# Score order in a TensorE attention loop: both scores of a cycle ahead of the values

**Profiler page.** How to read it: one execution, slowest core, us unless ns; L and a number is a source line. 1 busy time by engine, 2 the same in 40 slices (tenths; PEclk the granted TensorE clock), 3 DMA queues, 4 the chain that set the end, 5 groups by cost and what they waited for, 6 DMA issues and landing times.

```text
span 1833.6 us, 34603 instructions; the slowest of 8 cores (1819.8 to 1833.6 us)
## 1 busy us (share of the span) xinstructions
PE 1631.4 (89%) x12315; PEld 594.0 (32%) x12380; DVE 777.2 (42%) x1000; ACT 1390.0 (76%) x1568; POOL 230.7 (13%) x335
## 2 busy tenths in 40 slices
PE   3777699995678987799999999999999999999988
PEld 1333345541123422222223422224322234222233
DVE  3416678744785768833112222123231213312233
ACT  2435578746788699899997699996799986899930
POOL 1110111120011001111211021120011210021011
PEclk9887899997899999999999999999899999999999
DMA  8943355368666555721200021030011210320037
GB/s 175 249 163 150 126 196 189 123 211 275 187 174 199 152 199 163 224 64 43 81 30 30 24 57 44 30 84 33 26 34 41 77 34 1 64 64 30 24 126 259
DMA packets 58605, 204.18 MB, mean 111 GB/s; under 512 B 8388, under 2 KB 14532, under 8 KB 56648
## 3 DMA queue, kind: packets, MB, share of 16 engines
q1 hardware_dynamic: 31384, 122.25, 21.2%
q0 software_dynamic: 27056, 79.71, 15.1%
HBM read 159.99 MB, written 41.94 MB: 110 GB/s over the span
## 4 chain that ended last, share of the span: by engine, by line
PE 70%; ACT 9%; DMA 7%; DVE 7%; issue 5%; SPq 0%; ACTq 0%; DVEq 0%; POOL 0%; POOLq 0%
PE pw L1237 14%; PE pw L1145 13%; PE pw L1221 12%; PE pw L1166 12%; ACT PTW L693 7%; PE pw L1175 5%; DMA twb<-wupT 4%; PE pw L1095 4%; PE pw L1083 3%; PE pw L1256 3%; PE pw L1071 3%; PE pt L1053 2%; DMA q_sc<-kst 2%; DVE stat L758 1%; ACT nbuf L597 1%
## 5 line engine op out<-in xcount | busy, mean ns | idle before, releaser
L693 ACT ACTIVATE PTW<-pw 128x1024 bf16<-128x1024 f32 x1024 | 1014.1, 1023 | 92.8 <-PE pw L1147 55.4
L1145 PE MATMUL pw<-attnT,ktg 64*128 64x512 bf16 x1024 | 399.0, 392 | 53.3 <-ACT PTW L693 51.5
L1147 PE MATMUL pw<-attnT,ktg 64*128 64x512 bf16 x1024 | 401.1, 394 | 0.0
L1166 PE MATMUL pw<-PTW,vg 128*32 128x512 bf16 x4096 | 322.8, 393 | 9.6 <-DVE rawb L932 9.6
L1237 PE MATMUL pw<-wdn,hT 128*128 128x512 fp8e4 x1024 | 282.9, 383 | 0.0
L1145 PEld LDWEIGHTS pw<-attnT,ktg 64*128 64x128 bf16 x1024 | 94.3, 93 | 465.5 <-issue 465.0
L1221 PE MATMUL pw<-xf,wup 128*128 128x512 bf16 x1000 | 220.4, 379 | 3.9 <-ACT hT L699 2.2
L1175 PE MATMUL pw<-PTW,ones_bf 128*32 128x512 bf16 x2048 | 203.3, 387 | 0.0
L523 POOL DMA_DIRECT2D recs<-denb x128 | 65.1, 515 | 729.0 <-DVE denb L934 728.8
L932 DVE COPY rawb<-pw 128x512 f32<-128x512 f32 x32 | 22.1, 691 | 296.0 <-PE pw L1166 296.0
L699 ACT ACTIVATE hT<-pw 128x512 bf16<-128x512 f32 x128 | 76.0, 597 | 85.2 <-PE pw L1221 85.1
(11 more groups left out here) (95 smaller groups left out, 1395.0 us busy)
## 6 DMA issues: line engine op xcount, KB each, us to landing
twb<-wupT SPq DMA_DIRECT2D x64, 512.0 KB, 5.1
twb<-wdnT SPq DMA_DIRECT2D x64, 512.0 KB, 4.7
xbuf<-x_rot SPq DMA_DIRECT2D x14, 2048.0 KB, 10.3
kt_sc<-kst POOLq DMA_DIRECT2D x16, 512.0 KB, 8.5
vp_sc<-vst POOLq DMA_DIRECT2D x16, 512.0 KB, 4.1
recs<-denb POOLq DMA_DIRECT2D x128, 64.0 KB, 2.0
twb<-x_rot SPq DMA_DIRECT2D x16, 512.0 KB, 3.7
y_sc<-twb POOLq DMA_DIRECT2D x16, 512.0 KB, 2.9
```

Source lines behind the costliest of these rows:

```text
L693: s.activation(PTW[n % NPT][:, :], pW[n % 2][:, :], AF.Exp, bias=0.0, scale=SCALE).then_inc(a_e, 1)
L1145: t.matmul(pW[n % 2][:, 0:QTS], ktg[0:64, kc * 128:(kc + 1) * 128], attnT[0:64, col:col + QTS], start=True, stop=True)
L1147: t.matmul(pW[n % 2][:, 512:512 + QTS], ktg[64:128, kc * 128:(kc + 1) * 128], attnT[64:128, col:col + QTS], start=True, stop=True).then_in ...
L1166: ins = t.matmul(pNum[quad * 32:quad * 32 + 32, 0:QTS], vg[:, kc * 128 + quad * 32:kc * 128 + quad * 32 + 32], PTW[n % NPT][:, hd * 512:hd ...
```

**Starting point.**

| what | before |
|---|---|
| time, median of 3 runs | 1833.67 us (1832.43 to 1836.03) |
| profiled execution, its time | 1835.22 us |
| its slowest core's span | 1833.6 us |
| TensorE (PE) busy | 1631.4 us, 89% |
| ScalarE (ACT) busy | 1390.0 us, 76% |
| VectorE (DVE) busy | 777.2 us, 42% |
| exponentials, L693 | x1024, 1014.1 us |
| between 840 and 960 us (cycles with downs) | 113 exponentials, PE busy all of it |
| between 680 and 720 us (cycles without downs) | ACT busy all 40 us, PE 32.23 us |

**Task.**

```python
# x: (2, 8192, 1024); 16 heads of 64; keys and values from a stride-2 conv (4096 rows)
xn = layernorm(x)
q = xn @ q_w.T + q_b
xd = depthwise_conv3(xn, stride=2) + conv_b
k = xd @ k_w.T + k_b;  v = xd @ v_w.T + v_b
att = softmax(q @ k.T / 8)            # per head
attn = (att @ v) @ out_w.T + out_b
h = gelu(ternary_linear(xn, w_up))    # 4096 wide
ffn = ternary_linear(h, w_down)
y = x + attn + ffn
```

**Patch.** The second score of a cycle is issued right after the first, ahead of the values and denominators of the cycle before; the down matmuls then follow the denominators. Nothing else differs.

```diff
         for c in range(NPAIR + 1):
             scores(2 * c + 2)
+            scores(2 * c + 3)
             if c >= 1:
                 values(c - 1)
-            scores(2 * c + 3)
             for k in range(dn_slots(c - 1), dn_slots(c)):
                 down(k)
```

**Predicted.** TensorE paced cycles with downs; the new order's score-buffer loop would make them 2.235 us against 2.16 (two downs: 2.13 against 1.945). Four times (78 x 0.075 + 11 x 0.185) adds about 32 us: 1865 us, range 1834 to 1884.

**Outcome.** The kernel now needs 2.3% more time.

| | before | after |
|---|---|---|
| runs that are compared, us | 1832.43 to 1836.03 | 1871.41, 1874.01, 1884.75 |
| ratio, 95% interval | | 1.0233 [1.0169, 1.0297] |
| profiled execution, its time | 1835.22 us | 1871.41 us |
| its slowest core's span | 1833.6 us | 1869.8 us |
| exponentials between 840 and 960 us | 113 | 108 |

The kernel is slower. Two slow runs, 1870.5 us before and 1893.4 us after, are not compared, and of those that are, the run of 1884.75 us has the cores of one die at a lower clock (0.943 to 0.952, against 0.959 to 0.963 on the other) and widens the interval. By the other two the change costs 38 to 40 us.

A forecast was written before the change was run, and what follows sets the result against it.

The forecast's parts named there:

- TensorE saves a change of work: In cycles with downs, one change of work fewer cuts TensorE's own work from 2.16 to 2.055 us, 1.84 with two downs.
- The loop takes 2.63 us: Through two score buffers, the second score starts at the earliest 2.63 us after the first score of the cycle before.
- Half of the shortfall is paid: TensorE reaches the second score after 2.27 us; 2.27 + 2d = 2.63 gives a wait d of 0.18 us every cycle.
- The size: Cycles with downs add about 32 us in all; other cycles, bursts and front stay unchanged.
- The other side: Exponential follows its score sooner, the wait disappears, 37 us saved, 1797 us; chance of faster by over 0.2%: 0.14.

**Why the prediction was right.**

**The main cause.** The kernel became slower because the second score of a cycle, moved ahead of the values, now waits for the exponential that must empty its buffer, and TensorE, which takes its instructions in the program's order, holds back values and downs that were ready. Cycles with downs grew from 2.138 to 2.237 us on average; 356 of them make 35 us of the 38 to 40 us. With the exponentials cut to half their columns, the new order was 33 us faster than the old one; with two more down matmuls a cycle and whole exponentials, 29 us faster. In both the wait is gone, or nearly.

**TensorE saves a change of work: right.** The prediction held that a stream of 512 columns right behind one of its own kind costs 0.215 us and the first after a change of work about 0.105 us more, so TensorE's own cycle with three downs falls from 2.16 to 2.055 us. Where nothing waited, with half exponentials, it measured 2.05 us. The saving is real and was spent on the wait: over the cycles with downs the second scores came 71 us later in all than the 0.23 us behind the first that they take without a wait, against 356 x 0.105 = 37 us saved. The Trainium skill, "TensorEngine Tiling (Array Packing)", section Key Properties, says that changing the tiling mode drains TensorE. The traces fit that, as the second score after a score took 0.21 us and the first after downs 0.32 us; that the drain is what costs the difference is not shown.

**The loop takes 2.63 us: right.** It was added up from the trace of before, where it is slack: 0.54 us from score to exponential, 0.93 and 1.02 us for two exponentials, 0.14 us back to TensorE. After the change a round was 1135.78 - 1133.15 = 2.63 us in the trace. Two buffers are the point: a score may start when the exponential two before it is done, so the first score of a cycle starts a loop that the second score of the next cycle must wait out, unless TensorE comes there later. In the old order it came there later, after 3.24 us, because values and denominators stood between the two scores. The Trainium skill, "Perfetto Trace Analysis", section Optimization Strategy, says that the same gap repeating on the engine that should be saturated can mean too little SBUF or PSUM for the next tile. The trace fits that, with idle time before the scores up from 53.3 to 96.6 us; a run with a third score buffer was not made, so that one more buffer would help is not shown.

**Half of the shortfall is paid: right for cycles with three downs, wrong for most with two.** TensorE comes to the second score after 2.27 us, 0.36 us too early. A wait in one cycle also delays the next first score, so the prediction let half of the shortfall fall on every cycle: 2.235 us with three downs, 2.13 us with two. The trace shows full waits and none in turn, in nine of ten cycles with downs: the second score came 0.58 us after the first, in the next cycle 0.23 us, in the one after 0.79 us. What is fixed is the sum of a cycle without a wait and the one behind it: the loop of 2.63 us, and 1.84 us from the late second score to the next first one (1135.78 to 1137.62), together 4.47 us. That is twice 2.235 us. But a cycle with two downs mostly stood where nothing waits, 37 times of the 44 in this trace; what it saves, the score behind it waits longer (0.79 us instead of 0.58), and the pair takes 4.47 us all the same (1133.15 to 1137.62), not the forecast 2.235 + 2.13 = 4.365 us. 37 x 0.105 makes 4 us.

**The size: about 31 us forecast, 38 to 40 measured.** The cycles with downs were to cost 31.5 us and cost 35; the 4 us of the cycles with two downs make the difference. The cycles of before had been taken rightly, as 2.16 and 1.945 us. The cycles without downs were put at no change and showed none: in the 144 ahead of the first down the median was 1.88 us before and after. The other 3 to 5 us are not assigned to the change. The time is that of the slowest core, and the cores differ: from the first exponential to the first down they took 366.0 to 374.9 us before and 366.3 to 378.3 us after, while the mean of the eight spans grew by 34.9 us, from 1827.4 to 1862.3 us.

**The other side: its condition did not come, its price was real.** The strongest case against the forecast said that the wait would disappear if the exponential followed its score sooner, and 37 us be saved. The exponential followed after 0.55 us, as before. Where the wait did disappear, because the exponentials were half as long, 33 us were saved in the time, and 36.8 us between the first down and the last exponential.

**What to carry to other kernels.**

When two engines hand tiles back and forth through two buffers, work placed between the two producers is also the time in which the consumer empties a buffer. Before moving such work, add up the round (producer to consumer, two consumers, back) from the trace, also where it is slack, and compare it with the time at which the in-order engine will come round. If the round is longer, the engine waits; in this kernel about half of the difference was lost per cycle. An instruction that saves time by its place can cost more by waiting there.

**What was not expected.**

The wait does not settle to an even value: it mostly alternates between cycles, 0.58, 0.23 and 0.79 us from first to second score in three cycles running. A single cycle read from such a trace, 2.41 us (1130.74 to 1133.15) or 1.84 us (1133.15 to 1134.99), misjudges the rate; all cycles with downs together give 2.237 us. And a cycle with less work gains nothing where it has no wait, as the next cycle waits the longer for it.

With the old order and the exponentials cut to half their columns, ScalarE was idle for 53.0 of 120 us between 840 and 960 us and the cycles with three downs kept their 2.16 us, so an engine that had been busy 114.6 of those 120 us was not what set the pace.
